# Gate exponential moved from ScalarE to GpSimd, experts reordered on TensorE, and layer-1 weights loaded after the first routed rows

**Trace summary.** One profiled execution on the slowest core, in us unless ns is written; L12 is line 12 of the kernel. 1 busy time (PEld: TensorE's weight loads), 2 busy tenths in 40 slices (PEclk: granted clock), 3 DMA queues, 4 the chain that ended last, 5 costly groups with the idle time before them and its releaser, 6 DMA issues.

```text
span 775.2 us, 11794 instructions
## 1 busy us (share of the span) xinstructions
PE 649.6 (84%) x3226; PEld 468.6 (60%) x3227; DVE 487.4 (63%) x1720; ACT 311.2 (40%) x1001; POOL 264.1 (34%) x259
## 2 busy tenths in 40 slices
PE   5779798989999899978719999999284889898987
PEld 4447577666766677666515666566272566666765
DVE  3524886278864888466635777876476847465644
ACT  2515575376636675454301111111144436253531
POOL 0313654242314331521267777200536203031310
PEclk9579999999999999999959999999686599999999
DMA  8899000100000000203573222110221000000000
GB/s 296 283 386 359 4 1 1 14 3 1 1 8 21 0 0 0 91 2 90 170 220 95 59 52 58 42 47 28 74 89 54 22 1 1 14 2 14 0 15 14
DMA packets 45154, 51.14 MB, mean 66 GB/s; under 512 B 8325, under 2 KB 37769, under 8 KB 44848
## 3 DMA queue, kind: packets, MB, share of 16 engines
q1 hardware_dynamic: 39504, 43.09, 17.0%
q0 software_dynamic: 4896, 6.47, 3.2%
q10 hardware_dynamic: 704, 0.99, 0.4%
HBM read 34.91 MB, written 16.52 MB: 66 GB/s over the span
## 4 chain that ended last, share of the span: by engine, by line
PE 44%; issue 22%; DVE 12%; POOL 11%; ACT 7%; DMA 3%; POOLq 0%; DVEq 0%; SPq 0%; ACTq 0%
PE bank L1121 10%; PE bank L1156 5%; POOL swapped L863 4%; PE bank L1720 3%; PE bank L412 3%; PE bank L1752 2%; POOL kv_new L868 2%; POOL experts_w_w L1317 2%; PE bank L435 2%; ACT experts_w_w L2005 2%; PE bank L446 2%; PE bank L1683 2%; PE bank L308 1%; DVE experts_w_w L1921 1%; PE bank L336 1%
## 5 line engine op out<-in xcount | busy, mean ns | idle before, releaser
L1121 PE MATMUL bank<-experts_w_w,xT 128*128 x184 | 88.1, 603 | 2.1 <-DVE xT L1163 2.1
L863 POOL TENSOR_TENSOR swapped<-swapped,const 128x512 f32<-128x512 f32 x40 | 51.0, 1279 | 95.5 <-ACT swapped L808 95.3
L412 PE MATMUL bank<-normedT,ffn_wq_wo 128*128 128x256 f32 x256 | 63.5, 395 | 0.0
L773 ACT ACTIVATE probs<-probs,neg_max 128x128 f32<-128x128 f32 x128 | 49.8, 390 | 32.1 <-DVE neg_max L552 30.8
L868 POOL TENSOR_TENSOR kv_new<-kv_new,kv_old 128x512 f32<-128x512 f32 x32 | 33.3, 1039 | 84.9 <-DVE kv_old L713 84.9
L1607 POOL TENSOR_TENSOR experts_w_w<-experts_w_w,ffn_row_inv 128x512 f32<-128x512 f32 x24 | 24.7, 1039 | 109.8 <-DVE ffn_row_inv L1855 109.8
L446 PE MATMUL bank<-ffn_wq_wo,ffn_oT 128*128 128x256 f32 x256 | 61.2, 382 | 0.7 <-ACT ffn_oT L849 0.7
L412 PEld LDWEIGHTS bank<-normedT,ffn_wq_wo 128*128 128x128 f32 x256 | 49.4, 198 | 12.7 <-issue 6.6
L773 ACT ACTIVATE kv_new<-kv_new,kv_old 128x128 f32<-128x128 f32 x128 | 49.8, 390 | 18.0 <-DVE kv_old L575 17.5
L446 PEld LDWEIGHTS bank<-ffn_wq_wo,ffn_oT 128*128 128x128 f32 x256 | 46.2, 190 | 7.7 <-ACT ffn_oT L849 2.2
L1121 PEld LDWEIGHTS bank<-experts_w_w,xT 128*128 128x128 f32 x184 | 33.6, 194 | 27.3 <-issue 26.2
(11 more groups left out here) (274 smaller groups left out, 1502.6 us busy)
## 6 DMA issues: line engine op xcount, KB each, us to landing
routed_rows<-kv_old SPq DMA_DIRECT2D x17, 512.0 KB, 7.4
experts_w_w<-in_w SPq DMA_DIRECT2D x16, 512.0 KB, 10.5
ffn_wq_wo<-in_w SPq DMA_DIRECT2D x8, 512.0 KB, 6.2
x_in<-routed_rows SPq DMA_DIRECT2D x23, 128.0 KB, 2.0
expert_rows<-cond_v_masked SPq DMA_DIRECT2D x23, 128.0 KB, 1.7
ffn_wq_wo<-in_wq SPq DMA_DIRECT2D x1, 2048.0 KB, 12.1
ffn_wq_wo<-in_wo SPq DMA_DIRECT2D x1, 2048.0 KB, 17.3
x_in<-in_x SPq DMA_DIRECT2D x4, 256.0 KB, 5.1
```

What stands on the lines that cost most here:

```text
L412: last = nc.tensor.matmul(b[:, i * 256:(i + 1) * 256], w, xnT[:, k, :], start=(k == 0), stop=(k == KC - 1))
L773: last = a.activation(x, x, ACT.Exp, bias=nmax[:, n % 3, i:i + 1], scale=scale, accum_out=sums(n, i))
L863: g.tensor_tensor(sw, sw, sin_b.unsqueeze(1).broadcast_to([P, 4, P]), ALU.mult).then_inc(sin_ready, 1)
L1121: last = te.matmul(b[:, :], rowsT[:, k % 2, q, :], w13[:, w, bass.ds(e, 1), q, :], start=(q == 0), stop=(q == KC - 1))
```

**Old kernel.**

| what | value |
|---|---|
| time before, median of 3 runs | 780.46 us (778.85 to 781.13) |
| the profiled execution's own time, and its span | 777.07 us, 775.2 us |
| TensorE (matmul) busy | 649.6 us, 84% of the span |
| VectorE, ScalarE, GpSimd busy | 487.4, 311.2, 264.1 us |
| chain that ended last, by engine | TensorE 44%, issue 22%, VectorE 12%, GpSimd 11%, ScalarE 7%, DMA 3% |
| window 385 to 402 us (end of stage A to the first tile): DMA engines, rate | busy 0.90, 283 GB/s |
| same window: TensorE busy, granted clock | 1.55 of 17.00 us, 0.50 |
| GpSimd's existing power instructions, 128x1 | 556 to 670 ns each, 16 of them |

**Task.**

```python
def _L1_ffn_ref(x, gate_w, w1, b1, w2, b2, shared_w1, shared_b1, shared_w2, shared_b2):
    xf = x.reshape(-1, D)
    logits = xf @ gate_w
    top_logits, top_idx = jax.lax.top_k(logits, K)            # K = 2 of 8
    top_gates = jax.nn.softmax(top_logits, axis=-1)
    gates = jnp.sum(jax.nn.one_hot(top_idx, E) * top_gates[..., None], axis=1)
    h = gelu(jnp.einsum('nd,edh->neh', xf, w1) + b1)
    out_e = jnp.einsum('neh,ehd->ned', h, w2) + b2
    routed = jnp.einsum('ne,ned->nd', gates, out_e)
    shared = gelu(xf @ shared_w1 + shared_b1) @ shared_w2 + shared_b2
    return (routed + shared).reshape(B, S, D)
```

**Change tried.** It has three parts. The gate exponential becomes a power on GpSimd (Euler's number to the logit difference), and a one-column Gelu is put into ScalarE's program after the attention output's last copy, so that the table is loaded there. On TensorE, experts 6 and 7 and the first half of the gate logits stand at other places among the attention's matmuls, and VectorE adds expert 7 later. On the DMA queue, four layer-1 weights, a bias and the two broadcast rows are issued after the first row loads of the routed tiles, and VectorE's wait for the broadcast rows moves behind its first tile.

```diff
@@ -1594,6 +1594,9 @@
         gates_ready = sem("l1_gates_ready")
         out_stored = sem("out_stored")
         GATE_STEPS = 17
+        euler = sb("euler", [P, 2])
+        gelu_scratch = sb("gelu_scratch", [P, 1])
+        euler_ready = sem("euler_ready")
 
         def nth(i, m, u):
             return (i * NM + m) * 2 + u + 1
@@ -1624,11 +1627,22 @@
             dve.wait_ge(winner_step, n + 1)
             v.scalar_tensor_tensor(winner_i[:, :], winner[:, 0:16], -1.0, winner_f[:, :], ALU.add, ALU.add).then_inc(winner_ready, 1)
 
+        def pool_gate_exp(it):
+
+            pool, g = nc.gpsimd, nc.gpsimd
+            pool.wait_ge(gate_step, it * GATE_STEPS + 12)
+            g.tensor_tensor(pexp[:, 1, 0:2], euler[:, :], pexp[:, 0, 0:2], ALU.pow).then_inc(gate_exp, 1)
+
         def F_pool():
             pool, g = nc.gpsimd, nc.gpsimd
             for b in range(NSEQ):
                 E_gather(b)
-            for i in range(1, PAIRS):
+            g.memset(euler[:, :], 2.718281828459045).then_inc(euler_ready, 1)
+            pool.wait_ge(euler_ready, 1)
+            for i in range(1, PAIRS + 1):
+                pool_gate_exp(i - 1)
+                if i == PAIRS:
+                    break
                 for m in range(NM):
                     for u in range(2):
                         pool.wait_ge(l1_inv, nth(i, m, u))
@@ -1702,10 +1716,11 @@
 
         def pe_gate_logits(i):
             pe, te = nc.tensor, nc.tensor
-            for s in range(2):
-                drained(pe, Fa, i, ("XT", s))
+            drained(pe, Fa, i, ("XT", 0))
             b = claim(Fa, i, "logit")
             for s in range(2):
+                if s == 1:
+                    drained(pe, Fa, i, ("XT", 1))
                 for k in range(KC):
                     last = te.matmul(b[:, s * E1:(s + 1) * E1], xnT[:, k, s * P:(s + 1) * P], gate1[:, k, :],
                                      start=(k == 0), stop=(k == KC - 1))
@@ -1793,20 +1808,19 @@
                 if att:
                     pe_probsT(i, 2)
                     pe_att_out(i, 0)
+                if moe:
+                    pe_expert(it, 6)
+                if att:
                     pe_values(i, 2)
                 if ahead:
                     pe_kT(6)
                     pe_kT(7)
                     pe_qT(1)
-                if moe:
-                    pe_expert(it, 6)
                 if att:
                     pe_probsT(i, 3)
                     pe_att_T(i, 0)
                 if ahead:
                     pe_qT(2)
-                if moe:
-                    pe_expert(it, 7)
                 if att:
                     pe_values(i, 3)
                     if i + 1 < PAIRS:
@@ -1814,6 +1828,8 @@
                     pe_att_out(i, 1)
                 if ahead:
                     pe_qT(3)
+                if moe:
+                    pe_expert(it, 7)
                 if att:
                     pe_att_T(i, 1)
                     pe_gate_logits(i)
@@ -1977,15 +1993,15 @@
                 if att:
                     dve_probsT(i, 3)
                     dve_att_rows(i, "XT", 0, xnT)
-                if moe:
-                    dve_expert(it, 7)
                 if att:
                     dve_att_rows(i, "O", 1, oT)
                     if i + 1 < PAIRS:
                         dve_l1_max(i + 1, 0, 0)
                     dve_att_rows(i, "XT", 1, xnT)
-                    if i + 1 < PAIRS:
-                        dve_l1_max(i + 1, 0, 1)
+                if moe:
+                    dve_expert(it, 7)
+                if att and i + 1 < PAIRS:
+                    dve_l1_max(i + 1, 0, 1)
 
         def dve_kT(n):
             b = filled(nc.vector, E, 0, ("kT", n))
@@ -2016,8 +2032,6 @@
 
         def act_experts(it):
             act, a = nc.scalar, nc.scalar
-            act.wait_ge(gate_step, it * GATE_STEPS + 12)
-            a.activation(pexp[:, 1, 0:2], pexp[:, 0, 0:2], ACT.Exp).then_inc(gate_exp, 1)
             for hp in range(4):
                 b = filled(act, Fm, it, ("H", hp))
                 for i in range(2):
@@ -2061,6 +2075,7 @@
                 if ahead:
                     act_qT(2)
                 act_att_out(i, 1)
+                nc.scalar.activation(gelu_scratch[:, :], b1_s[:, 0:1], ACT.Gelu)
                 if ahead:
                     act_qT(3)
 
@@ -2122,25 +2137,19 @@
             filled(sp, Af, PAIRS - 1, "wo")
             for e in range(E0 // 2, E0):
                 sp.dma_start(w2e[:, e, :, :], t["w2"][e, :, :].rearrange("(c p) n -> p c n", p=P)).then_inc(w2_loaded, 16)
-            sp.dma_start(w_qkv, t["Wqkv1"].rearrange("(c p) n -> p c n", p=P)).then_inc(l1_loaded, 16)
-            sp.dma_start(sw1, t["sw1"].rearrange("(c p) n -> p c n", p=P)).then_inc(l1_loaded, 16)
-            sp.dma_start(sw2, t["sw2"].rearrange("(c p) n -> p c n", p=P)).then_inc(l1_loaded, 16)
-            sp.dma_start(wo_1, t["Wo1"].rearrange("(c p) n -> p c n", p=P)).then_inc(l1_loaded, 16)
             sp.dma_start(gate1, t["gate1"].rearrange("(c p) n -> p c n", p=P)).then_inc(l1_loaded, 16)
             sp.dma_start(b1_s, t["b1"].rearrange("e p -> p e"), allow_slow_non_contiguous=True).then_inc(l1_loaded, 16)
             sp.dma_start(sb1_s, t["sb1"].rearrange("(c p) -> p c", p=P), allow_slow_non_contiguous=True).then_inc(l1_loaded, 16)
-            sp.dma_start(b2_s, t["b2"]).then_inc(l1_loaded, 16)
-
-            drained(sp, Af, PAIRS - 1, "logit")
-            sp.wait_ge(written_out, 16)
-            sp.dma_start(written, wl_d.rearrange("(o n) -> o n", o=1).broadcast_to([P, NSEQ * P])).then_inc(written_in, 16)
-            sp.dma_start(row_no, t["row_no"].rearrange("(o n) -> o n", o=1).broadcast_to([P, NSEQ * P])).then_inc(written_in, 16)
+
 
             sp.wait_ge(tile_e_ready, 1)
             sp.wait_ge(scattered, 16 * 2 * NSEQ)
             C_load(0, 0)
             C_load(0, 1)
             C_load(0, 2)
+            sp.wait_ge(written_out, 16)
+            sp.dma_start(written, wl_d.rearrange("(o n) -> o n", o=1).broadcast_to([P, NSEQ * P])).then_inc(written_in, 16)
+            sp.dma_start(row_no, t["row_no"].rearrange("(o n) -> o n", o=1).broadcast_to([P, NSEQ * P])).then_inc(written_in, 16)
 
             def step(j, k):
                 C_load(j, k + 2)
@@ -2148,7 +2157,12 @@
 
             step(0, 1)
             sp.dma_start(x_all[:, :, :], t["x"].rearrange("s p d -> p s d")).then_inc(x_again, 16)
+            sp.dma_start(w_qkv, t["Wqkv1"].rearrange("(c p) n -> p c n", p=P)).then_inc(l1_loaded, 16)
+            sp.dma_start(sw1, t["sw1"].rearrange("(c p) n -> p c n", p=P)).then_inc(l1_loaded, 16)
             step(0, 2)
+            sp.dma_start(sw2, t["sw2"].rearrange("(c p) n -> p c n", p=P)).then_inc(l1_loaded, 16)
+            sp.dma_start(wo_1, t["Wo1"].rearrange("(c p) n -> p c n", p=P)).then_inc(l1_loaded, 16)
+            sp.dma_start(b2_s, t["b2"]).then_inc(l1_loaded, 16)
             with sp.Fori(1, STEPS - 1) as j:
                 step(j, 1)
                 step(j, 2)
@@ -2208,11 +2222,11 @@
             dve.wait_ge(ident_loaded, 16)
             A_run(dve, A_dve)
             B_dve()
-            dve.wait_ge(written_in, 32)
 
             def first():
                 C_rowsT_copy(0, 0)
                 C_dve_step(0, 0)
+                dve.wait_ge(written_in, 32)
 
             C_run(dve, first, C_dve_step, lambda: (C_dve_step(STEPS - 1, 2, more=False), C_hidT_copy(STEPS - 1, 2)))
             winners_dve()
```

**Estimate beforehand.** Bounds: a transfer (the last scatter) at the routed tiles' start, TensorE's own order in the layer-1 rounds. Terms 2.0 + 3.2 + 3.6 + 0.5 = 9.3 us off 780.46 gave 771.5 us, range 767.0 to 777.0.

**After the run.** The kernel now needs 1.4% less time.

The changed kernel takes 770.41 us (median of 4 runs, 770.0 to 770.9) against 780.8 us for the kernel before (4 runs): a ratio of 0.9862, with a 95% interval of 0.9825 to 0.9899, so it is faster by about 1.4%.

A forecast was written before the change was run, and what follows sets the result against it.

The forecast's parts named there:

- Scatter at the start of the tiles: Start of routed tiles: moving layer-1 loads behind the first row loads shortens TensorE's wait for the last scatter, about 2.0 us.
- The danger named: Routed tiles: moved loads hold two row loads and broadcast rows delay VectorE, costing 15.6 us, 786.8 us total; slower given 0.05.
- slack of about two tiles: Routed tiles: a row load has about two tiles of slack, so the starvation danger was given little weight.
- Gate exponential: Layer-1 rounds 0 and 1: the third hidden block's 1.58 us wait for ScalarE goes, 2 x 1.6 = 3.2 us.
- Order of experts and logits: Layer-1 rounds: experts 6, 7 and half the logits fill TensorE's waits, about 1.2 us three times, 3.6 us.
- the first round's half of the logits: First attention round: it gains from the logits' move alone, 0.5 us.
- 1.1 + 0.56 + 0.56 - 0.5: Per round: expert 6 fills 1.1 us, expert 7 and half the logits 0.56 us each, less expert 7's 0.5 us overfill.
- a little is lost again: Remark on the order's sum per round, given without a size of its own, in reaching about 1.2 us.
- Power on GpSimd: Gates' chain: the power costs more than the exponential's 0.2 us, but is off the path as VectorE idles 7.83 us.

**Why the prediction came out right in sum and wrong in two terms.**

The prediction was 771.5 us from 780.46; measured are 770.41 us, a ratio of 0.9862 (0.9825 to 0.9899) to the kernel before. Nearly all of the gain is in the last stage, layer 1's attention and mixture, which runs in rounds. Each of its last four rounds begins on TensorE with four hidden blocks, 32 matmuls; they share two PSUM banks, so the third block can start only when ScalarE has read the first one for its Gelu. The main cause is the gate exponential's move off ScalarE: with the old order of TensorE it alone shortens these four rounds by 7.16 us (146.27 to 139.11), and with it back on ScalarE the whole kernel takes 776.99 us, 0.9987 of the kernel before (0.9963 to 1.0011). The terms, one by one:

- **Scatter at the start of the tiles, 2.0 us forecast, about 0.2 us measured.** The forecast was that the last scatter of routed rows lands sooner when layer-1 loads no longer surround it, and that the tiles start sooner by as much. The first half was right: without 2.3 MB of loads around it the last scatter landed in 2.40 us instead of 5.46 us. The step that failed is that this shortens the stage by nearly as much. From the first of the last scatters to the third tile's result matmuls the kernel before takes 36.40 us and the changed one 36.18; with the moved loads alone it is 36.38, and with all but the moved loads 36.48. In the other three changed kernels, all with the moved loads, it is 36.41, 35.90 and 34.99, so the gain lies between nothing and 1.4 us. TensorE had been idle for 14.12 us (before) and 11.24 us (after), and starts the first tile at 1.2 GHz. With the loads early that tile takes 5.11 and 5.17 us; with them late it starts earlier and takes 6.61, 6.70, 6.54, 5.96 and 5.13 us in five traces, because more of it runs before the clock rises. The traffic of the moved loads was not what slowed it: in the trace with 5.13 us the DMA engines were busy too (shares of 0.67 and 0.82 in the two halves of the tile), but the clock was back in the second half (0.93). These two windows of the changed kernel cover its first tile (the column after the POOL count is the granted clock):

```profile
407.00:410.20 3.20, 3.20 (x4) 1.50 (x5) 0.00 (x0) 0.00 (x0) 2.29 (x4) 0.50 0.69 178
410.20:413.40 3.20, 3.20 (x5) 1.16 (x4) 0.00 (x0) 0.60 (x1) 2.55 (x3) 0.58 0.72 216
```

  and these two the kernel before's, in which the clock is back for the second half:

```profile
405.60:408.80 3.20, 3.20 (x5) 1.42 (x6) 0.00 (x0) 0.00 (x0) 2.58 (x3) 0.56 0.26 56
408.80:412.00 3.20, 2.09 (x7) 0.84 (x5) 1.21 (x3) 0.60 (x1) 2.29 (x4) 1.00 0.08 11
```

- **The danger named, row loads starved behind the moved loads, 15.6 us if it came.** It came, in small: one row load, issued just after 1.8 MB, took 6.22 us where the median is 2.0 (5.93 to 6.29 us in the five traces with moved loads), and that tile took 7.16 us from result to result (424.99 to 432.15) instead of 5.82, 1.3 us. The slack of about two tiles was counted from when a load may be issued; here SyncE issued it (424.82) only after it had waited until the first tile's result could be stored (421.50) and had issued x and two weights (to 424.1). The Trainium skill, page "DMA: Bandwidth & Descriptors", section "Queues, rings and completion order", says that on each DMA engine the descriptors of one ring are consumed in order. The 6.22 us behind 1.8 MB on the same queue agree with that.
- **Gate exponential, 3.2 us forecast, 7.16 us measured.** The prediction counted only rounds in which TensorE showed an idle time before the third hidden block, and nothing where it ran at the lower clock without a wait. That is the step that failed. All four rounds of the kernel before took 9.0 us for the four blocks, whether as 3.70 + 1.58 of waiting + 3.72 or in one piece with a stretch at 1.2 GHz, and in all four the third block started 5.27 or 5.28 us after the first. With the moved loads alone, which leave these rounds as they were, the last round shows the wait (1.57 us) where the kernel before shows the lower clock, and it takes 9.0 us as well. ScalarE's exponential, which waits for the gates' logits and VectorE's chain of twelve steps, together with the table load behind it, released the first block's bank only then. With the power on GpSimd the blocks take 7.15 to 7.17 us in every round: 1.85, 1.99, 1.84 and 1.48 us less per round. By this account the gain in the rounds with the lower clock took both the earlier release and the full clock. In the three traces with the exponential on ScalarE (the kernel before, the moved loads alone, and the change without the power) the hidden blocks show the lower clock in 4 of 12 rounds, in the four traces with the power in none of 16; that the wait brings the lower clock about is likely from this, but it was not tried by itself.
- **Order of experts and logits, 3.6 us forecast, 3.59 us measured on top of the power, and the first round's half of the logits, 0.5 us forecast, 0.45 us measured (from the transposed attention rows to the hidden blocks 1.40 us instead of 1.85).** The step was that each moved piece of TensorE's work fills a wait, and its total came out, 1.2 us in each of three rounds; its terms did not, so that total is partly luck. As listed (1.1 + 0.56 + 0.56 - 0.5) they add up to 1.7 us, and no row shows the 0.5 us that was taken off as "a little is lost again". At the end of round 0, against the kernel with the power and the old order: the two experts, 0.96 us of work each, add 0.01 us (2.68 to 2.69) and 0.13 us (3.75 to 3.88) where they now fill waits; the stretch they left gets only 1.14 us shorter (4.00 to 2.86), as a new wait of 0.56 us for ScalarE's copy of the probabilities opens there; and half of the logits gives 0.18 us (1.86 to 1.68), not 0.56. That makes 1.18 us. What was not foreseen either: the same order is worth only 0.77 us while the exponential is on ScalarE, because expert 7 on VectorE delays the gates' chain and lengthens ScalarE's wait from 1.58 to 2.12 us. The two parts are not additive.
- **Power on GpSimd.** It takes 0.69 us where the exponential took 0.20, but the gates are ready 4.4 us before TensorE transposes them (675.2 and 679.64): off the path, as forecast.
- **The one-column Gelu** that loads the table early contributes nothing: without it the rounds take 36.96, 36.99, 36.58 and 25.07 us, as with it.

So 1.8 us too much at the tiles and 4.0 us too little at the gates partly cancelled: that the sum came so close is luck. The sum was forecast at 9.3 us; the stretches of the traces sum to 11.2 us (0.22 + 0.25 + 10.75), the medians differ by 10.4 us.

**What to carry to other kernels.**

Before a stretch is written off as bound by a slow clock, look at when the other engine releases the next buffer: where the release and the next matmul fall together (714.3 and 714.33 us here, and the same 5.27 us after the first block as in the rounds with a visible wait), a wait is hidden under the slow matmuls, and taking it away can pay as much as in the rounds that show it. A tiny operation that waits for a long chain should not stand at the head of an engine's queue of bulk work: moved to an idle engine it cost 0.5 us more by itself and gave 7.2 us. When a transfer ahead of an idle TensorE is shortened, look at the clock at which the work behind it starts and at what is queued behind the loads that were moved, since here these took back between 1.7 us and all of a 3.06 us gain.

**What the runs showed that was not expected.**

- A switch of ScalarE from Exp to Gelu cost 1.28 us and little more: the exponential ends at 712.13, the load starts at 712.15 and the Gelu at 713.44. The Trainium skill, page "ScalarE: Activation LUTs", section "What ACT_TABLE_LOAD costs", gives about 1283 ns for the load and about 1380 ns for a drain beside it, 2.66 us in all. The load's 1.28 us agrees; the drain does not show in this trace, and the measurement decides.
- The load that belongs to a Gelu can run well ahead of it: without the one-column Gelu it started 0.02 us after the copy before it and 3.98 us before the Gelu (664.92 and 668.90). It does not always: the load of the exponential's table ahead of layer 1's first softmax waited 4.55 us for VectorE in the kernel before. What decides this is open.
